# A token mixer at the end of an eight-stage kernel: its tile loop written out, its logits and exponentials one tile further ahead, its weights made in the attention before it

## The chip, the cores and the metric

The kernel runs on one core of a Trainium2 chip. A core has a matrix engine (TensorE, PE in the rows), a vector engine (DVE), a scalar engine (ACT), GpSimd (POOL) and a queue engine that starts transfers (SyncE, SP). They run side by side and wait for each other by counting semaphores: an instruction adds one to a named counter when it is done, and `wait_ge(counter, n)` holds an engine until the counter is at n. Each engine takes its instructions strictly in the order in which they were written. On-chip data lies in SBUF (128 partitions); matmul results lie in PSUM, in eight banks of 128 x 512 floats. The metric is device time in microseconds.

## What is computed

`x` (2048 rows of 128 features) goes through four pairs of a graph layer and a token layer, each added to `x` behind a layer norm. The change lies in the last pair:

```
# L3_gnn: attention over 2048 nodes, twice (positive and negative scores), joined and passed through elu
x = x + elu(concat(softmax(e, mask) @ h, -softmax(-e, mask) @ h) @ wtrans)        # h = layernorm(x)
# L3_ffn: "slices", 8 heads of 64
sw    = softmax_over_64(((h @ W_x.T + b_x per head) @ W_slice.T + b_slice) / temp)  # 2048 x 8 x 64
st    = (h @ W_fx.T + b_fx).T @ sw / sum_over_rows(sw)                              # 8 x 64 x 64
ot    = hydra(st)                                                                   # a small recurrence over 64 slices
x     = x + (sw @ ot) @ out_w.T + out_b
```

The kernel multiplies `W_x`, `W_slice` and the temperature into one 128 x 512 matrix (`logit_w`) and all biases into one row of 512 (`logit_c`), which is split into three bf16 parts (`c_parts`) and added by one matmul with ones.

## The kernel before, in words

Everything is written out by hand: each engine has its own program for each stage, and their order is the order of the code; no scheduler moves anything. Rows are held as 16 tiles of 128, in four chunks of four tiles.

**The last attention** (`gat_tensor`, `gat_scalar`, `gat_vector` with L = "L3"). It runs in eight segments, a chunk times a sign. For each segment and each of 16 source tiles j, ACT scales a row of exponentials (L514), DVE takes a minimum or maximum and multiplies with the adjacency (`weigh`, L578), and TensorE accumulates the result times the values in four matmuls of two passes each (L452). The buffer between DVE and TensorE has four slots (SLOTS). `spread_rise` (L426) prepares the next segment. Ahead of the first segment TensorE runs 12 idle matmuls (`warm`, L321), which only keep it busy. `attend` reads a finished segment, `add_rows` and `add_negative` add it to x (the two halves of elu), and the layer norm of the next stage follows chunk by chunk, in between the tiles of the next segment: `norm_stats` (L275, L278), a root (`norm_std` on ACT), `norm_vector` and `norm_scalar` for the rows, `norm_tensor` and `norm_turned` for the transposed rows `hT`. For the fourth chunk all this comes after the last segment, with 40 idle matmuls on TensorE.

**The slice weights** (`slice_weights_tensor`, L1562 and L1564; the first half of `slice_vector`, L1760 to L1789). Thirty-two small matmul passes make `logit_w` and `logit_c` in PSUM, DVE divides them by the temperature, splits the bias and clears five buffers. All of it waits until the rows of the attention are in x, because the destination lies where the adjacency was.

**The slice loop** (second half of `slice_tensor` and its fellows). For each of the 16 tiles of rows:

- TensorE makes the logits in two passes and adds the bias (L1586, L1587).
- DVE takes the maximum of each head (L1798) and subtracts it (L1800): `centred`.
- ACT takes the exponential (L1685).
- DVE sums by head (L1810) and takes the reciprocal (L1814).
- POOL multiplies (L1749) and adds the result to the running sum `s_acc` (L1753).
- TensorE accumulates rows times weights (L1596) and transposes the weights (L1600); ACT copies them out (L1707).

Three rounds of four tiles are a loop at run time (`Fori`), the last four are written out. [...] Counters in this loop have a credit of 2 added at the start, so that "two tiles back" can be waited for from the first tile on. The logits of tile i+2 stand ahead of the matmul of tile i on TensorE; the maximum of tile i+1 stands ahead of the sum of tile i on DVE. Exponentials, weights and logits have two buffers each.

**After the loop** come the column sums, a division, the recurrence and the last 128 matmul passes; nothing there is touched but the number of a PSUM bank. The transfers for that part are issued by SyncE when the attention's rows are in x.

## Time and profile before

| | us |
|---|---|
| median of 3 runs | 987.42 (984.93 to 990.68) |
| the profiled execution, device time | 988.26 |
| its span in the trace | 986.3 |
| TensorE busy | 909.3 (92%) |
| DVE busy | 704.6 (71%) |
| ACT busy | 583.0 (59%) |
| POOL busy | 191.5 (19%) |

The trace starts at 0; the last attention has its first matmul with weights at 735.98 and its last one ends before 858.9; the slice loop's tiles lie between about 874 and 930; the span ends at 986.3. The profiled execution is 0.84 us over the median, so durations summed from the trace are compared with 988.26 and then moved down by that.

### The profile page before, as it was taken

To read this page: it belongs to the slowest core of one execution; us is meant where nothing else is said; L and a number is where in the kernel's file an instruction comes from. 1 tells how busy PE (TensorE), PEld (TensorE's weight loads), DVE (VectorE), ACT (ScalarE), POOL (GpSimd) and SP (SyncE) were. 2 spreads that over 40 slices of the span, in tenths; PEclk is the share of its full clock that TensorE was granted. 3 is DMA by queue.
4 is the path that set the end of the run, shared out by engine and by line. 5 is a ranking of instruction groups with operands and counts; after the bars stand their busy time and mean duration, and the time that the engine had idled before them with its cause. 6 is when DMAs were issued, how large, how long until landed. Compare 5 with 4: busy or idle time off the path is not lost.

```text
span 986.3 us, 15836 instructions
## 1 busy us (share of the span) xinstructions
PE 909.3 (92%) x5667; PEld 736.5 (75%) x5667; DVE 704.6 (71%) x1422; ACT 583.0 (59%) x1004; POOL 191.5 (19%) x192
## 2 busy tenths in 40 slices
PE   5998999989988978978999999999999999978798
PEld 4998778869976545546668887778779999943467
DVE  3897699858977786763455677776558998867661
ACT  5886788657745443323127888888478777535330
POOL 3001122000013475632100121220000000027700
PEclk9999999999999997878999999999999999979999
DMA  9930343100000000010003111120000000040001
GB/s 193 213 63 1 102 161 107 44 1 1 2 1 1 1 1 1 1 27 18 1 1 113 64 65 64 65 86 34 1 2 1 2 1 2 1 168 0 1 1 44
DMA packets 29706, 40.74 MB, mean 41 GB/s; under 512 B 4704, under 2 KB 25840, under 8 KB 27312
## 3 DMA queue, kind: packets, MB, share of 16 engines
q1 hardware_dynamic: 21312, 31.38, 9.8%
q0 software_dynamic: 8320, 8.39, 5.2%
q8 instruction: 45, 0.74, 0.3%
q14 instruction: 29, 0.24, 0.1%
HBM read 46.97 MB, written 1.18 MB: 49 GB/s over the span
## 4 chain that ended last, share of the span: by engine, by line
PE 71%; DVE 13%; issue 6%; POOL 4%; ACT 3%; DMA 2%; DVEq 0%; POOLq 0%; SPq 0%; ACTq 0%
PE ps L719 25%; PE ps L452 22%; PE ps L1431 4%; PE ps L321 3%; DMA adjT<-in_adjT 2%; PE ps L1677 1%; DVE h_parts L847 1%; POOL big L1749 1%; PE ps L426 1%; DVE stats L275 1%; PE ps L1073 1%; PE ps L329 1%; DVE big L1281 1%; PE ps L749 1%; PE ps L745 1%
## 5 line engine op out<-in xcount | busy, mean ns | idle before, releaser
L452 PE MATMUL ps<-G,big 128*128 128x129 f32 x2048 | 234.6, 275 | 2.7 <-DVE big L578 2.6
L452 PEld LDWEIGHTS ps<-G,big 128*128 128x128 f32 x2048 | 231.1, 192 | 4.2 <-DVE big L578 3.5
L578 DVE SCALAR_TENSOR_TENSOR big<-big,F,adjT 128x512 f32<-128x512 f32 x256 | 184.3, 747 | 29.6 <-PE ps L452 7.8
L514 ACT ACTIVATE big<-ps,KF 128x512 f32<-128x512 f32 x256 | 157.9, 703 | 17.8 <-DVE big L578 14.4
L719 PE MATMUL ps<-h_parts,w_parts 128*128 128x512 f32 x576 | 163.4, 393 | 2.8 <-DVE h_parts L847 2.7
L719 PE MATMUL ps<-hT_parts,w_parts 128*128 128x512 f32 x576 | 164.1, 396 | 0.0
L847 DVE TENSOR_TENSOR h_parts<-big,h_parts 128x1024 fp32r<-128x1024 f32 x96 | 124.4, 1296 | 49.9 <-ACT h_parts L789 49.7
L784 ACT ACTIVATE big<-ps,b_T 128x512 f32<-128x512 f32 x192 | 131.4, 687 | 38.7 <-PE ps L719 38.6
L719 PEld LDWEIGHTS ps<-h_parts,w_parts 128*128 128x128 f32 x576 | 106.6, 188 | 30.0 <-DVE h_parts L847 5.9
L719 PEld LDWEIGHTS ps<-hT_parts,w_parts 128*128 128x128 f32 x576 | 109.8, 191 | 23.4
L789 ACT CAST h_parts<-big 128x1024 fp32r<-128x1024 f32 x96 | 100.8, 1050 | 4.6 <-ACT big L784 0.3
L321 PE MATMUL ps<-zeros 128*128 128x256 bf16 x662 | 83.5, 286 | 4.9 <-DVE x L1479 4.2
L321 PEld LDWEIGHTS ps<-zeros 128*128 128x128 bf16 x662 | 67.3, 103 | 18.9 <-DVE x L1479 4.6
L907 POOL CAST w_parts<-expert_in 128x256 fp32r<-128x256 f32 (+1 forms) x32 | 18.3, 572 | 307.1 <-PE ps L719 182.1
L1749 POOL TENSOR_TENSOR big<-big,s_rec 128x512 f32<-128x512 f32 x16 | 16.7, 1042 | 226.2 <-DVE s_rec L1814 226.1
L314 ACT ACTIVATE big<-x,shift,rstd 128x128 f32<-128x128 f32 x64 | 28.1, 486 | 33.2 <-DVE shift L303 33.2
L861 DVE TENSOR_TENSOR rows<-ps,big 128x512 f32<-128x512 f32 x56 | 38.5, 688 | 12.6 <-PE ps L719 12.1
L290 ACT ACTIVATE std<-mean_var 128x4 f32<-128x4 f32 x28 | 5.8, 206 | 67.0 <-DVE mean_var L278 66.7
L865 DVE TENSOR_TENSOR big<-big,rows 128x512 f32<-128x512 f32 x56 | 43.6, 779 | 1.9
L1431 PE MATMUL ps<-big,adjT 128*128 128x385 bf16 x256 | 43.3, 327 | 0.0
L909 POOL TENSOR_TENSOR w_parts<-expert_in,w_parts 128x256 fp32r<-128x256 f32 (+1 forms) x32 | 38.1, 1189 | 2.6
L334 ACT COPY hT<-ps 128x512 f32<-128x512 f32 x32 | 18.5, 580 | 33.8 <-PE ps L329 33.5
(303 smaller groups left out, 1196.8 us busy)
## 6 DMA issues: line engine op xcount, KB each, us to landing
big<-comb_L SPq DMA_DIRECT2D x16, 1024.0 KB, 4.8
adjT<-in_adjT POOLq DMA_DIRECT2D x8, 1024.0 KB, 31.0
expert_in<-in_L_ffn_W SPq DMA_DIRECT2D x16, 256.0 KB, 5.0
adjT<-in_L_hyinT SPq DMA_DIRECT2D x1, 2336.0 KB, 10.0
expert_in<-in_L_ffn_W SPq DMA_DIRECT2D x16, 128.0 KB, 4.5
x<-in_x SPq DMA_DIRECT2D x4, 256.0 KB, 4.7
adjT<-in_L_hyoutT SPq DMA_DIRECT2D x1, 1024.0 KB, 5.8
out<-x SPq DMA_DIRECT2D x4, 256.0 KB, 2.3
```

The lines of the kernel that those rows point to most:

```text
L321: pe.matmul(ps[:, bank, 0:256], zeros[:, 0:P], zeros[:, 0:256], start=True, stop=True)
L452: mm = pe.matmul(ps[:, b0 + i // 2, i % 2 * VC:(i % 2 + 1) * VC], PR[:, j % SLOTS, i * P:(i + 1) * P], G[:, sign, j, :], start=(j == 0 and ...
L514: act.activation(scaled[:, j % AHEAD, :], ps[:, 6 + k % 2, :], ACT.Identity, bias=0.0, scale=KF[:, sign, j:j + 1]).then_inc(S("scaled"), 1)
L578: dve.scalar_tensor_tensor(PR[:, j % SLOTS, :], scaled[:, j % AHEAD, :], F[:, sign, j:j + 1], adjT[:, j, c * 512:(c + 1) * 512], ALU.min i ...
L719: mm = pe.matmul(out, w[p], xs[q], start=first and step == 0, stop=last and step == 2, skip_group_check=True)
L784: act.activation(act_h[:, i % RING, :], ps[:, 4 + i % RING, :], ACT.Gelu if L == "L0" else ACT.Relu, bias=b1_T[L][:, e * HC[L] + k:e * HC[ ...
L789: act.copy(h_parts[:, 0, (i - 1) % RING:(i - 1) % RING + 2, :], act_h[:, (i - 1) % RING:(i - 1) % RING + 2, :])\
L847: dve.tensor_tensor(h_parts[:, 1, r:r + 2, :], act_h[:, r:r + 2, :], h_parts[:, 0, r:r + 2, :], ALU.subtract)\
L861: dve.tensor_tensor(y_mixed[:, c % 2, :], ps[:, c, :], row, ALU.mult).then_inc(S("prod"), 1)
L865: dve.tensor_tensor(out_T[:, c, :], out_T[:, c, :], y_mixed[:, c % 2, :], ALU.add)\
L909: pool.tensor_tensor(w_parts[:, s, w, 1, 0:H], raw, w_parts[:, s, w, 0, 0:H], ALU.subtract)\
L1431: mm = pe.matmul(ps[:, b, 0:PW], adjT[:, j, i * P:(i + 1) * P], sage_y[:, j, 0:PW], start=(j == 0), stop=(j == NT - 1))
```

## The change

Four things are changed; what is computed stays the same.

1. The slice weights are made at the start of the last attention. TensorE's 32 passes take the place of the 12 idle matmuls there, in banks 4 and 5. DVE's work on them is cut in three steps, behind the tiles j = 4, 7 and 10 of the first segment. `logit_w` and `logit_c` have moved out of the adjacency's memory.
2. The fourth chunk's rows are no longer finished after the attention. `add_rows`, `add_negative`, `norm_stats` and `norm_vector` stand in DVE's slice loop at tiles 0, 1, 3 and 5; the root is taken on POOL by a power (`norm_pool`) at tile 5; the transposes are at tile 7 on TensorE. The 40 idle matmuls are gone.
3. The slice loop is written out for all 16 tiles, and reads `hT` and the rows in place; the copies of `stage` are gone. Logits have four PSUM banks and TensorE makes those of tile i+3 ahead of the matmul of tile i; exponentials and weights have three buffers, and DVE centres tile i+2 ahead of the sum of tile i.
4. POOL clears three buffers (L1738 to L1740 of the new program) when the last attention matmul is done, which DVE did before; the running sum starts from tile 0's weights and isn't cleared.

The core of the diff (`...` stands where lines are left out; the removed lines are in the listing above):

```diff
         s_logit = big[:, o5:o5 + 1024].rearrange("p (b n) -> p b n", b=2)
-        s_exp = big[:, o5 + 1024:o5 + 2048].rearrange("p (b n) -> p b n", b=2)
...
-        s_acc = big[:, o5 + 3072:o5 + 3584]
-        s_hT = big[:, o5 + 3584:o5 + 4096].rearrange("p (i n) -> p i n", n=P)
-        s_h = big[:, o5 + 4096:o5 + 4608].rearrange("p (i d) -> p i d", d=D)
...
+        def rooted_by_pool(n, c):
+
+            return n == 4 or n == 7 and c == NG - 1
...
             spread_rise(*segments[0])
-            warm(pe, 0, 12)
+            if L == "L3":
+                slice_weights_tensor(pe)
...
+                    if L == "L3" and k == SEG0[L] and j in (4, 7, 10):
+                        slice_weights_vector(dve, (j - 4) // 3)
...
             attend(*segments[-1])
-            add_rows(NG - 1)
+            if L == "L3":
+                return
...
+            def logits(i):
+                if i % 4 == 0:
+                    hT_ready(pe, n, i // 4)
+                on_tile(pe, "s_sub", i - 4)
+                pe.matmul(ps[:, LOGITS[i % 4], :], hT[:, i * P:(i + 1) * P], logit_w, start=True, stop=False)
+                pe.matmul(ps[:, LOGITS[i % 4], :], ones_bf[:, :], c_parts[:, :], start=False, stop=True)\
...
+            pe.wait_ge(S("att_pos"), NG)
+            for i in range(3):
+                logits(i)
+            hT_ready(pe, n, NG - 2)
+            for w in range(0, SI, 256):
+                pe.matmul(ps[:, 4, w:w + 256], zeros[:, 0:P], zeros[:, 0:256], start=(w == 0), stop=False,
+                          skip_group_check=True)
+            pe.wait_ge(S("att_neg"), NG)
+            warm(pe, 2, 26)
+            for i in range(NT):
+                if i == 7:
+                    norm_tensor(pe, n, NG - 1, 5)
+                if i + 3 < NT:
+                    logits(i + 3)
+                on_tile(pe, "s_sw", i)
+                pe.matmul(ps[:, 4, :], h_all[:, i, :], s_sw[:, i % 3, :], start=False, stop=False,
+                          skip_group_check=True).then_inc(S("s_A"), 1)
+                on_tile(pe, "s_swT", i - 2)
+                for k in range(4):
+                    mm = pe.transpose(ps[:, 2 + i % 2, k * P:(k + 1) * P], s_sw[:, i % 3, k * P:(k + 1) * P],
...
+            def exps(i):
+                on_tile(act, "s_sub", i)
+                on_tile(act, "s_sw", i - 3)
+                act.activation(s_exp[:, i % 3, :], s_logit[:, i % 2, :], ACT.Exp).then_inc(S("s_exped"), 1)
+
+            exps(0)
+            exps(1)
+            for i in range(NT):
+                if i == 1:
+                    exponential(act, "L3", NG - 1)
+                if i + 2 < NT:
+                    exps(i + 2)
+                on_tile(act, "s_turned", i)
+                if i == 4:
+                    act.wait_ge(S("x_updates"), need["slice"])
+                act.copy(sw_T[:, :, i * P:(i + 1) * P],
+                         ps[:, 2 + i % 2, :].rearrange("p (k n) -> p k n", k=4)).then_inc(S("s_swT"), 1)
+                if i == 5:
+                    norm_scalar(act, n, NG - 1)
+                if i == 7:
+                    norm_turned(act, n, NG - 1, 5)
...
-                    pool.tensor_tensor(s_acc, s_acc, s_sw[:, b, :], ALU.add).then_inc(S("s_acc"), 1)
+            pool.wait_ge(S("weights_used"), NT * (SEG0["L3"] + 2 * NG))
+            pool.memset(block_o[:, :, :], 0.0).then_inc(S("y_block"), 1)
+            pool.memset(hc_raw[:, :, :], 0.0).then_inc(S("y_clear"), 1)
+            pool.memset(hy_mix, 0.0).then_inc(S("y_clear"), 1)
+            for i in range(NT):
+                if i == 5:
+                    norm_pool(pool, n, NG - 1)
+                on_tile(pool, "s_rec", i)
+                on_tile(pool, "s_turned", i - 3)
+                if i >= 3:
+                    pool.wait_ge(S("s_acc"), max(1, i - 3))
+                pool.tensor_tensor(by_head(s_sw[:, i % 3, :]), by_head(s_exp[:, i % 3, :]),
+                                   heads8(s_rec[:, i % 2, :], P, SG), ALU.mult).then_inc(S("s_sw"), 1)
+                if i:
+                    on_tile(pool, "s_sw", i)
+                    if i > 1:
...
+        def slice_weights_vector(dve, step):
+            if step == 0:
+                dve.wait_ge(S("logits_loaded"), later("logits_loaded", 16 * 5))
+                dve.tensor_scalar(temp_b, temp_b, 1e-6, None, ALU.max).then_inc(S("s_temp"), 1)
+                dve.memset(ones_bf[:, :], 1.0).then_inc(S("s_c_parts"), 1)
+                dve.memset(c_parts[:, :], 0.0).then_inc(S("s_c_parts"), 1)
+                dve.memset(ones[:, :], 1.0).then_inc(S("s_zeroed"), 1)
+                dve.wait_ge(S("s_temp"), later("s_temp", 1))
+                dve.reciprocal(temp_b, temp_b).then_inc(S("s_temp"), 1)
+            if step == 1:
+                dve.wait_ge(S("s_weights"), later("s_weights", 1))
+                dve.wait_ge(S("s_temp"), later("s_temp", 2))
+                dve.tensor_tensor(by_head(logit_w), by_head(ps[:, 4, :]), heads8(temp_b, P, SG), ALU.mult)\
+                    .then_inc(S("s_logit_w"), 1)
+                dve.tensor_tensor(by_head(logit_c), by_head(ps[:, 5, :]), bs_b.unsqueeze(1).to_broadcast([P, SH, SG]),
+                                  ALU.add).then_inc(S("s_bias_sum"), 1)
+            if step == 2:
...
+                    .then_inc(S("s_logit_w"), 1)
+                dve.wait_ge(S("s_logit_w"), 2)
...
+            def centred(i):
                 b = i % 2
-                on_tile(dve, g, "s_logits", i)
-                on_tile(dve, g, "s_exped", i - 2)
...
+            for i in range(NT):
+                if i + 2 < NT and i:
+                    centred(i + 2)
+                b = i % 2
+                on_tile(dve, "s_exped", i)
+                on_tile(dve, "s_rec", i - 2)
+                dve.tensor_reduce(s_sum[:, b, :], by_head(s_exp[:, i % 3, :]), AX.X, ALU.add)\
+                    .then_inc(S("s_summed"), 1)
+                on_tile(dve, "s_summed", i)
+                on_tile(dve, "s_sw", i - 2)
+                dve.reciprocal(s_rec[:, b, :], s_sum[:, b, :]).then_inc(S("s_rec"), 1)
+                if i == 0:
+                    centred(2)
+                    add_rows(dve, "L3", NG - 1)
+                if i == 1:
+                    add_negative(dve, "L3", NG - 1)
+                if i == 3:
+                    norm_stats(dve, n, NG - 1)
+                if i == 5:
+                    norm_vector(dve, n, NG - 1)
```

How the instructions stand. First DVE at the start of the last attention; L578 and L609 are the weighing of one tile, before and after. Before:

```order
L561 TENSOR_SCALAR rise_at<-scores,bound 128x16 [waits bound]
L565 TENSOR_SCALAR rise_at<-rise_at 128x16 [waits rise_cut]
L567 TENSOR_SCALAR s_rel<-scores,bound 128x16
L578 SCALAR_TENSOR_TENSOR big<-big,F,adjT 128x512 [waits weights_used,scaled,F]
L578 SCALAR_TENSOR_TENSOR big<-big,F,adjT 128x512 [waits weights_used,scaled] x19
L586 RECIPROCAL rowrec<-ps 128x4 [waits weights_used]
L593 TENSOR_TENSOR big<-ps,rowrec 128x512 [waits rowrec]
```

After:

```order
L609 SCALAR_TENSOR_TENSOR big<-big,F,adjT 128x512 [waits weights_used,scaled,F]
L609 SCALAR_TENSOR_TENSOR big<-big,F,adjT 128x512 [waits weights_used,scaled] x4
L1763 TENSOR_SCALAR expert_in<-expert_in 128x8 [waits gat_loaded]
L1764 MEMSET ones_bf 128x128
L1765 MEMSET c_parts 128x256
L1766 MEMSET ones 128x128
L1768 RECIPROCAL expert_in<-expert_in 128x8 [waits g_x_bias]
L609 SCALAR_TENSOR_TENSOR big<-big,F,adjT 128x512 [waits weights_used,scaled] x3
L1772 TENSOR_TENSOR expert_in<-ps,expert_in 128x512 [waits g_x_bias,g_x]
L1774 TENSOR_TENSOR top<-ps,expert_in 128x512
L609 SCALAR_TENSOR_TENSOR big<-big,F,adjT 128x512 [waits weights_used,scaled] x3
L1778 TENSOR_TENSOR top<-top,expert_in 128x512 [waits s_bias_sum]
```

Twenty weighings stood in one row; now five small operations stand behind the fifth of them, two behind the eighth, and five behind the eleventh, of which the first is shown. (Some counters serve twice: `gat_loaded` here counts the loads of the slice weights, `g_x` their matmuls.)

Next DVE at the end of the attention; L599 and L630 are its last subtraction. Before, down to the first two operations of the slice weights:

```order
L599 TENSOR_TENSOR big<-big 128x512 [waits att_neg]
L611 SCALAR_TENSOR_TENSOR x<-big,x 128x512 [waits att]
L622 SCALAR_TENSOR_TENSOR x<-big,x 128x512 [waits elu_sum,elu]
L275 BN_STATS stats<-x 128x6 [waits x_updates]
L275 BN_STATS stats<-x 128x6 x3
L278 BN_AGGR mean_var<-stats 128x2 [waits stats] x4
L301 RECIPROCAL rstd<-std 128x4 [waits std]
L303 SCALAR_TENSOR_TENSOR shift<-mean_var,rstd 128x4 [waits rstd]
L307 TENSOR_SCALAR big<-x,mean_var,rstd 128x128 [waits h_turned]
L307 TENSOR_SCALAR big<-x,mean_var,rstd 128x128
L1760 TENSOR_SCALAR expert_in<-expert_in 128x8 [waits gat_loaded]
L1761 MEMSET ones_bf 128x128
```

After, down to the first row addition (L556):

```order
L630 TENSOR_TENSOR big<-big 128x512 [waits att_neg]
L1797 TENSOR_REDUCE s_max<-ps 128x8 [waits s_logits]
L1801 TENSOR_TENSOR big<-ps,s_max 128x512 [waits s_maxed]
L1797 TENSOR_REDUCE s_max<-ps 128x8 [waits s_logits]
L1801 TENSOR_TENSOR big<-ps,s_max 128x512 [waits s_maxed]
L1812 TENSOR_REDUCE s_sum<-big 128x8 [waits s_exped]
L1816 RECIPROCAL s_rec<-s_sum 128x8 [waits s_summed]
L1797 TENSOR_REDUCE s_max<-ps 128x8 [waits s_sub,s_logits]
L1801 TENSOR_TENSOR big<-ps,s_max 128x512 [waits s_exped,s_maxed]
L556 SCALAR_TENSOR_TENSOR x<-big,x 128x512 [waits att]
```

The row additions and the norm stood between the subtraction and the slice weights; now the maximum of tile 0 (L1797) follows the subtraction, and the first row addition stands behind the third tile's centring.

Last, TensorE in one tile of the slice loop. Before, in the written-out part (logits, bias, matmul with the weights, transposes):

```order
L1586 MATMUL ps<-adjT,big 128x512 [waits s_sub,s_stagedT]
L1587 MATMUL ps<-c_parts,ones_bf 128x512
L1596 MATMUL ps<-big 128x512 [waits s_staged,s_sw]
L1600 MATMUL ps<-ident,big 128x128 [waits s_swT]
L1600 MATMUL ps<-ident,big 128x128 x3
```

After:

```order
L1586 MATMUL ps<-expert_in,hT 128x512 [waits s_sub]
L1587 MATMUL ps<-c_parts,ones_bf 128x512
L1605 MATMUL ps<-big 128x512 [waits s_sw]
L1609 MATMUL ps<-ident,big 128x128 [waits s_swT]
L1609 MATMUL ps<-ident,big 128x128 x3
```

The five rows are in the same order; the logits belong to the tile three ahead of that of the matmul, where they belonged to the tile two ahead. On DVE the maximum, the difference, the sum and the reciprocal keep their order too, with the centring two tiles ahead of the sum and not one.

## Rows read from the trace of the kernel before

**Rows 1.** The page's chain that ended last, shares by engine.

```profile
PE 71%; DVE 13%; issue 6%; POOL 4%; ACT 3%; DMA 2%; DVEq 0%; POOLq 0%; SPq 0%; ACTq 0%
```

**Rows 2.** Chain of waits, 859 to 882: start us, us, what.

```profile
859.83 0.70 DVE big L599
...
874.03 2.04 PE ps L1586 x2
...
881.22 1.05 POOL big L1749
```

**Rows 3.** Timeline, two tiles of the loop: start us, us, engine, line, operation.

```profile
897.00 1.04 POOL L1749 TENSOR_TENSOR big<-big,s_rec 128x512 f32<-128x512 f32 x1 [0.74 <-DVE s_rec L1814]
...
898.10 1.12 PE L1596 MATMUL ps<-big 128*128 128x512 f32 x2 [0.57 <-POOL big L1749]
...
899.50 1.02 PE L1586 MATMUL ps<-adjT,big 128*128 128x512 f32 x2
...
900.78 0.69 DVE L1798 TENSOR_REDUCE s_max<-ps 128x8 f32<-128x512 f32 x1 [0.96 <-PE ps L1587]
...
902.11 0.68 DVE L1810 TENSOR_REDUCE s_sum<-big 128x8 f32<-128x512 f32 x1
...
902.82 0.20 DVE L1814 RECIPROCAL s_rec<-s_sum 128x8 f32<-128x8 f32 x1
...
903.10 1.04 POOL L1749 TENSOR_TENSOR big<-big,s_rec 128x512 f32<-128x512 f32 x1 [0.83 <-DVE s_rec L1814]
```

**Rows 4.** Timeline: idle matmuls ahead of the loop, multiplies of tiles 1, 14, 15.

```profile
878.37 3.00 PE L321 MATMUL ps<-zeros 128*128 128x256 bf16 x26
...
884.81 1.04 POOL L1749 TENSOR_TENSOR big<-big,s_rec 128x512 f32<-128x512 f32 x1 [1.13 <-DVE s_rec L1814]
...
924.73 1.04 POOL L1749 TENSOR_TENSOR big<-big,s_rec 128x512 f32<-128x512 f32 x1 [0.94 <-DVE s_rec L1814]
...
927.07 1.05 POOL L1749 TENSOR_TENSOR big<-big,s_rec 128x512 f32<-128x512 f32 x1
```

**Rows 5.** Windows, TensorE: stretch, its us, busy (x), granted clock, DMA share, GB/s.

```profile
881.20:929.50 48.30, 39.74 (x140) 1.00 0.00 0
```

**Rows 6.** Groups by line: POOL's power and the addition before it.

```profile
L285 POOL TENSOR_TENSOR rstd<-std,power 128x4 f32<-128x4 f32 x4 | 4.1, 1030 | 0.3
...
L283 POOL TENSOR_SCALAR std<-mean_var 128x4 f32<-128x4 f32 x4 | 1.1, 285 | 12.4 <-DVE mean_var L278 12.4
```

**Rows 7.** DMA issues: the largest load, KB, us to landing.

```profile
adjT<-in_L_hyinT SPq DMA_DIRECT2D x1, 2336.0 KB, 10.0
```

**Rows 8.** Timeline, POOL in an earlier stage.

```profile
395.90 4.65 POOL L1205 TENSOR_TENSOR big<-big,small_in 128x256 f32<-128x256 f32 x1 [2.35 <-DVE rows L1354]
```

**Rows 9.** Timeline at the start of the last attention.

```profile
733.93 1.30 PEld L321 LDWEIGHTS ps<-zeros 128*128 128x128 bf16 x12
...
735.08 4.07 DVE L578 SCALAR_TENSOR_TENSOR big<-big,F,adjT 128x512 f32<-128x512 f32 x6 [1.71 <-issue]
...
735.98 2.02 PE L452 MATMUL ps<-G,big 128*128 128x129 f32 x16 [0.46 <-DVE big L578]
...
738.73 14.46 PE L452 MATMUL ps<-G,big 128*128 128x129 f32 x128
```

**Rows 10.** Timeline, the slice weights where they were.

```profile
864.61 0.27 DVE L1762 MEMSET c_parts<- 128x256 uint32 x1
...
865.11 1.86 PEld L1562 LDWEIGHTS ps<-expert_in 64*128 64x128 f32 x16
...
866.89 2.47 PEld L1564 LDWEIGHTS ps<-expert_in 64*128 64x128 f32 x16
...
869.59 0.69 DVE L1768 TENSOR_TENSOR adjT<-ps,expert_in 128x512 f32<-128x512 f32 x1 [4.47 <-PE ps L1564]
...
873.25 0.68 DVE L1783 TENSOR_TENSOR c_parts<-c_rest,c_parts 1x512 bf16<-1x512 f32 x1
```

**Rows 11.** Windows, TensorE, one microsecond.

```profile
868.00:869.00 1.00, 1.00 (x7) 0.53 1.10 395
```

More of the change, by code:

```diff
@@ L298, in norm_vector @@
             tiles = slice(4 * c, 4 * c + 4)
-            if n != 4:
+            if not rooted_by_pool(n, c):
                 dve.wait_ge(S("std"), NG * n + c + 1)
@@ L432, in gat_tensor @@
             spread_rise(*segments[0])
-            warm(pe, 0, 12)
+            if L == "L3":
+                slice_weights_tensor(pe)
+            else:
+                warm(pe, 0, 12)
             for k, c, sign in segments:
@@ L537, in gat_scalar, with add_rows, add_negative @@
                 hT_high(act, n + 1, NG - 1)
+        def add_rows(dve, L, c):
+            tiles = slice(4 * c, 4 * c + 4)
+            at = {"L0": 0, "L1": NG, "L3": 2 * NG}[L] + c + 1
+            dve.wait_ge(S("att"), at)
+            if L == "L1":
+                dve.tensor_tensor(x[:, tiles, :], x[:, tiles, :], att[:, c % 2, :, :], ALU.add)\
+                    .then_inc(S("x_updates"), 1)
+            else:
+                dve.scalar_tensor_tensor(x[:, tiles, :], att[:, c % 2, :, :], 0.0, x[:, tiles, :],
+                                         ALU.max, ALU.add).then_inc(S("elu_sum"), 1)
+        def add_negative(dve, L, c):
+            if L == "L1":
+                return
+            tiles = slice(4 * c, 4 * c + 4)
+            at = {"L0": 0, "L3": NG}[L] + c + 1
+            dve.wait_ge(S("elu"), at)
+            dve.wait_ge(S("elu_sum"), at)
+            dve.scalar_tensor_tensor(x[:, tiles, :], elu[:, c % 2, :, :], 1.0, x[:, tiles, :],
+                                     ALU.min, ALU.add).then_inc(S("x_updates"), 1)
         def gat_vector(dve, L, n):
@@ L1696, in slice_scalar @@
-            hT_ready(act, n)
-            act.wait_ge(S("h_rows"), 8 * (n + 1))
-            act.wait_ge(S("h_rows_act"), 8 * (n + 1))
-            for i in range(4):
-                stage(0, i, True)
-            def body(g, last):
-                for i in range(4):
-                    if not (last and i == 3):
-                        exps(g, i + 1)
-                    on_tile(act, g, "s_turned", i)
-                    act.copy(sw_T[:, :, bass.ds(g * 512 + i * P, P)],
-                             ps[:, 3 + i % 2, :].rearrange("p (k n) -> p k n", k=4)).then_inc(S("s_swT"), 1)
-                    if not last:
-                        stage(g, i + 4, False)
@@ L1966, in program @@
         CREDITS |= {name: 2 for name in CHUNKS}
-        CREDITS |= {name: 2 for name in TILES}
         @block.gpsimd
@@ L2059, in _ @@
             for s in STAGES:
-                if s == "slice":
-                    slice_weights_tensor(pe, need[s])
                 if s[:3] == "gnn":
```

215 lines of the change are left out of this document (61 added, 154 removed).

## The prediction

> **What bounds the kernel now.** I read the shares of the chain of waits first. They name TensorE for 71% of the span, the vector engine for 13% and GpSimd for 4% [rows 1], so most of the kernel is bound by matmuls that this change leaves alone. What matters is the stretch that it rewrites: from the last attention matmul to the last of the 16 tiles of the slice loop. I read that stretch as the chain in order of time, then as the timeline.
>
> The chain crosses the handoff in this way: the last subtraction of the attention starts at 859.83, the first logits matmul only at 874.03, and the first tile's weights are normalised on GpSimd at 881.22 [rows 2]. In those 21 us the kernel adds the last chunk's rows, normalises and transposes them, makes the slice weights, splits the bias and clears buffers, one after the other.
>
> The loop then has a fixed rhythm. I follow one tile's multiply on GpSimd to that of the tile two later [rows 3]: multiply 897.00, the matmul with its result 898.10, the next logits 899.50 (behind four transposes), their maximum 900.78, the sum 902.11, the reciprocal 902.82, the multiply 903.10. That is 6.10 for two tiles. The parts are 1.10 + 1.40 + 1.28 + 1.33 + 0.71 + 0.28. Seven multiplies lie between tile 1 at 884.81 and tile 15 at 927.07, where six steps of 6.10 and one of 5.67 lie [rows 4]. No engine is full: TensorE is busy 39.74 of 48.30 us there, at a granted clock of 1.00 [rows 5]. A multiply and an add on GpSimd take 2.34 when nothing else holds them (924.73 to 927.07, where no logits are left to make) [rows 4]. So the loop is bound by a ring through four engines, and the first question is whether the new order opens that ring.
>
> **The ring in the new order.** Before, TensorE in tile i makes the logits of i+2 and the vector engine takes the maximum of i+1 ahead of its sum of i. Now they are i+3 and i+2. Both have moved by one, so the distance between them is what it was. In the new order the multiply of tile i lets TensorE do its matmul and transposes, and only then the logits of i+4, which stand next in its order. The vector engine must take the maximum and the difference of i+4 before it gets to the sum of i+2, and that sum leads to the multiply of i+2. The ring has the same members over the same two tiles. The third bank of exponentials frees the scalar engine, which is no member. I therefore keep 6.10 for two tiles. The lower bound of a pair is 2 x 2.34 = 4.68, GpSimd alone; the upper bound I leave at 6.10 but for the clock (below).
>
> **The handoff.** In the new order nothing stands between the last subtraction (859.83, done at 860.49 with its signal) and the first maximum, since the first three logits run on TensorE right behind the attention and are ready by 859.9. From there two maxima and differences at 1.33 each, one sum 0.71 and the reciprocal with its signal 0.28 [rows 3] give 3.65: the multiply of tile 0 is at 864.1 instead of 881.2. Tile 1 is what the odd half of the ring starts from. TensorE has three pairs of logits (3 x 1.09), a clearing of 0.2 and 26 idle matmuls of 3.0 [rows 4] from 858.6, so it starts tile 3's logits at 865.1, and they are seen at 866.4. Then 1.33 + 0.71 + 0.28: tile 1's multiply comes at 868.7, where it was at 884.81 [rows 4]. That is 16.1 earlier. The rows of the last chunk (two operations of about 0.7, statistics of 1.15, two row scalings) now stand between tiles on the vector engine. They fall largely into its waits for logits, about 0.8 a tile, and where they don't they push tiles 2 and 4, in the half of the ring that is ahead. The root has moved to GpSimd: 1.03 for the power and 0.28 for the sum before it [rows 6], with the gap 1.4, behind tile 4's add and ahead of tile 5's multiply. Tile 5 is in the late half; it has 0.3 to spare, so this costs 1.1 (bounds 0 and 1.4).
>
> Tile 15's multiply: 868.7 + 6 x 6.10 (to tile 13) + 1.1 + 2 x 2.34 (three tiles without logits now, two before) = 911.1. Before: 927.07. **Gain 16.0.** What follows, the norms and the small recurrence, keeps its order and its durations.
>
> The three clearings moved to GpSimd have no row of their own; taken as long as an add or not at all they end between 858.9 and 862.7, before its first multiply at 864.1, so they cost 0 either way. The first add of the running sum is gone, and it stood on no waited path. The 32 staging copies leave the scalar engine, which waits for TensorE anyway. The loads of the last stage start when the rows are updated, now at about 870 and not 862; the largest lands in 10.0 [rows 7] and is needed after the loop, so there are 20 us of cover.
>
> By a rule of the Trainium skill (SBUF — State Buffer, Who interferes with whom), a vector instruction with two SBUF inputs and a GpSimd instruction that reads SBUF exclude each other, each for its whole length. In the trace a GpSimd multiply of 128x256 took 4.65 while the vector engine ran such instructions [rows 8], half the size of one that takes 1.04 in this loop [rows 3], which agrees. The maxima, differences and sums have one SBUF input at most, but the two row additions have two. By that rule they would meet a multiply or an add once each, and the sum would be up to 1 to 2 us worse.
>
> **The price in the attention.** The slice weights are made where 12 idle matmuls filled TensorE's wait for the first attention weights. Those began at 733.93 (weight load) and the attention's matmuls at 735.98 [rows 9]. Sixteen of the small passes take 1.86, the second sixteen 2.47 where the clock fell in their course [rows 10]. At full clock 32 take 3.72, so the attention starts at 737.8: **1.8 late** (2.4 by the second row).
>
> The vector engine gets three packets behind tiles 4, 7 and 10 of the first segment: five small ones (the largest memset 0.27 [rows 10], together 1.0), 1.3 (two of 0.69), and 3.0 (from the end of 870.9 to 873.9, five in a row [rows 10]). It weighs a tile in 0.68 (six in 4.07) and TensorE uses one in 0.90 (16 in 14.46) [rows 9]; at most four tiles lie between them. TensorE is through with tile 3 at about 742.2 and so frees tile 7. Then the vector engine needs 0.4 for signals, 0.68, 1.3, 3 x 0.68, 3.0 and 0.75 for tile 11: ready at 750.4. TensorE wants it after seven tiles, at 748.5: **1.9 late**. The bounds are 0, if its lead swallows all, and 5.3, if nothing does. TensorE is never idle in the rest of this attention, so both delays last: 3.7 (bounds 1.8 and 7.7).
>
> **Sum.** 16.0 - 3.7 = 12.3. The profiled execution took 988.26 (span 986.3), so it would take 976.0. It lies 0.84 above the median of the runs, 987.42, so I forecast **975.1**, with 973 to 977.5 for this case alone.
>
> **Rivals.**
> 1. *The forecast*, ring of 6.10 kept, clock kept: 975.1. Chance 0.58.
> 2. *The clock falls at the start of the attention.* In the old place the granted clock was 0.53 from 868 to 869 [rows 11], in the middle of just these small matmuls with a mostly idle engine before them, and stayed at half (1.2 GHz of 2.4) until TensorE had worked without a break from 874.0 to about 878. Now the same matmuls follow a stretch of small work, in place of idle ones that kept the clock. Against it: the stretch before was at full clock, and eight full-width passes stand ahead. Price: about 4 us at half rate lose 2.0; if it falls while the small ones still run, 4.0. Time 977 to 979. Chance 0.28.
> 3. *The ring opens* and GpSimd bounds the loop. For it: exponentials two tiles ahead. Against it: the order above. From 868.7, 14 x 2.34 + 1.4 puts tile 15 at 902.9, gain 24.2, less 3.7: 967. Chance 0.07.
> 4. *Slower: the loop runs at half clock.* Its place is the ring; of 6.10, 2.4 are matmul time that doubles (two passes of logits took 2.04 at half clock [rows 2], 1.02 at full [rows 3]). Seven pairs cost 16.8: 992. It decides from 12.3 / 2.4, five pairs or 10 tiles on, at half clock. For it: three more gaps in TensorE's early tiles. Against it: the old loop, as sparse, kept 1.00 throughout. Chance 0.03.
> The rest, 0.04, is lesser surprises of both signs.
>
> **Range and chances.** 970 to 980.5 holds the first two, the port conflict and the attention bounds up to about 5 above the forecast's own. About 0.5% (5 us) is what a measurement of this kernel can tell from no change. Faster by more than that: rivals 1 to 3 and most of the rest, 0.94; within it 0.03; slower 0.03.
>
> **What would show it.** The multiply of tile 0 is 5 to 6 us behind the last attention matmul, not 22. The multiplies of tiles 7, 9, 11 and 13 are 6.1 apart, with the vector engine's maximum still waiting for logits. In the attention's first segment TensorE waits about 2 us once, for tile 11, and its matmuls start 1.8 later. If multiplies come every 2.4 us, my reading of the ring is wrong; if the maximum never waits for logits, likewise. If the first segment shows no wait, my count of the vector engine's lead is. A clock under 1.00 between 734 and 745 is rival 2.

## The result and the profile after

The changed kernel takes 982.7 us in the median of 9 runs (979.49 to 986.15), the kernel before 986.26 beside it (984.55 to 990.68): a ratio of 0.9946, with a 95% interval of 0.9928 to 0.9963. By the medians the gain is 3.6 us where 12.3 were forecast; the ratio, taken of the same runs, would make it 5.3 (3.6 to 7.1). 982.7 lies above the range of 970 to 980.5. A gain under 5 us is what the forecast called no change, with a chance of 0.03. The profiled execution took 986.15 (span 984.3), 3.4 more than the median and the most of the nine runs.

The chain of the page, beside [rows 1]: TensorE up from 71% to 72%, GpSimd from 4% to 6%, the vector engine down from 13% to 11%.

```profile
PE 72%; DVE 11%; issue 6%; POOL 6%; ACT 3%; DMA 2%; POOLq 0%; SPq 0%; DVEq 0%; ACTq 0%
```

To compare executions whose earlier stages differ by a few microseconds, I cut each into three lengths: the **attention**, from the start of its first weight spread (L428, L426 before) to the end of its last matmul; the **loop**, from there to the last tile's multiply on GpSimd (L1748); and the **tail**, from there to the end of the span.

| | attention | first multiply | loop | tail | sum |
|---|---|---|---|---|---|
| before | 125.80 | +22.37 | 68.22 | 59.2 | 253.2 |
| after | 134.37 | +5.22 | 53.88 | 62.1 | 250.4 |
| forecast for after | 129.5 | +5.5 | 52.5 | 59.2 | 241.2 |

**The loop** came near the forecast: 14.3 shorter, where about 16 were expected. The chain of waits after (start us, us, what), beside [rows 2, 3]: idle matmuls, then tile 1's multiply at 878.01, 9.7 behind the last attention matmul; later 6.09 from one multiply to that of two tiles on, 902.91 to 909.00.

```profile
871.73 2.84 PE ps L323 x26
...
878.01 1.05 POOL big L1748
...
902.91 1.04 POOL big L1748
...
909.00 1.04 POOL big L1748
```

The vector engine's timeline shows what closes the ring: the maximum of a tile waits for TensorE's logits, 2.17 at 900.58, where TensorE has the last chunk's transposes ahead of the logits, and 1.48 at 906.68, where it hasn't. The rows before those are the second row addition (L567) and the norm of the last chunk (L305, L309), with the same norm operations of an earlier chunk on top for comparison; more on them below.

```profile
718.62 0.16 DVE L305 SCALAR_TENSOR_TENSOR shift<-mean_var,rstd 128x4 f32<-128x4 f32 x1
718.70 0.60 DVE L309 TENSOR_SCALAR big<-x,mean_var,rstd 128x128 f32<-128x128 f32 x2
...
878.13 1.47 DVE L567 SCALAR_TENSOR_TENSOR x<-big,x 128x512 f32<-128x512 f32 x1 [0.20 <-ACT big L475]
...
891.67 1.00 DVE L305 SCALAR_TENSOR_TENSOR shift<-mean_var,rstd 128x4 f32<-128x4 f32 x1 [1.45 <-POOL rstd L287]
892.60 1.55 DVE L309 TENSOR_SCALAR big<-x,mean_var,rstd 128x128 f32<-128x128 f32 x2
...
900.58 0.69 DVE L1797 TENSOR_REDUCE s_max<-ps 128x8 f32<-128x512 f32 x1 [2.17 <-PE ps L1587]
...
906.68 0.69 DVE L1797 TENSOR_REDUCE s_max<-ps 128x8 f32<-128x512 f32 x1 [1.48 <-PE ps L1587]
```

**The attention** did not come as forecast. TensorE's timeline at its start, beside [rows 9]: the 32 narrow passes (L1572, L1574) take 6.3 until the first attention matmul (L457) at 741.31, 7.4 behind the spread where it was 2.9. That matmul's group then takes 3.81 where it took 2.02, and at 756.13 TensorE waits 1.56 for the vector engine.

```profile
733.93 1.16 PE L428 MATMUL ps<-ident,Rcol 128*128 128x128 f32 x8 [0.79 <-ACT Rcol L507]
735.01 2.95 PE L1572 MATMUL ps<-expert_in 64*128 64x64 f32 x16
737.76 3.62 PE L1574 MATMUL ps<-expert_in 64*128 64x64 f32 x16
741.31 3.81 PE L457 MATMUL ps<-G,big 128*128 128x129 f32 x16
...
756.13 4.06 PE L457 MATMUL ps<-G,big 128*128 128x129 f32 x34 [1.56 <-DVE big L609]
```

The windows say why (the stretch, its us, then busy time of PE, PEld, DVE, ACT and POOL, granted clock, DMA share, GB/s): the clock fell within the first microsecond of the passes, to 0.50 (1.2 GHz of 2.4), and came back ten microseconds later. In the tail it fell again, 938 to 944, where the kernel before kept 1.00.

```profile
735.00:736.00 1.00, 1.00 (x9) 0.99 (x9) 0.04 (x1) 0.83 (x2) 0.00 (x0) 0.92 0.00 0
736.00:746.00 10.00, 10.00 (x48) 9.88 (x48) 4.88 (x11) 6.90 (x12) 0.00 (x0) 0.50 0.01 2
746.00:747.00 1.00, 1.00 (x10) 1.00 (x10) 0.00 (x0) 0.69 (x1) 0.00 (x0) 0.96 0.00 0
...
938.00:944.00 6.00, 6.00 (x29) 4.21 (x29) 2.80 (x10) 1.81 (x3) 0.00 (x0) 0.50 0.01 3
```

### The profile page after: what moved, and what is told of

Same layout as the page of the kernel before. It is cut to its first block, busy times and chain, and to the rows that moved or that the text cites. A ratio compares the mean times of both kernels' runs of the same rounds, so it can differ in the third digit from the quotient of the medians.

```text
span 984.3 us, 15506 instructions
## 1 busy us (share of the span) xinstructions
PE 907.5 (92%) x5615; PEld 740.5 (75%) x5615; DVE 702.2 (71%) x1417; ACT 574.4 (58%) x969; POOL 194.2 (20%) x196
## 4 chain that ended last, share of the span: by engine, by line
PE 72%; DVE 11%; issue 6%; POOL 6%; ACT 3%; DMA 2%; POOLq 0%; SPq 0%; DVEq 0%; ACTq 0%
PE ps L731 25%; PE ps L457 22%; PE ps L1443 4%; PE ps L323 3%; DMA adjT<-in_adjT 2%; POOL big L1754 2%; PE ps L1682 1%; PE ps L428 1%; DVE h_parts L859 1%; PE ps L761 1%; PE ps L1085 1%; POOL big L1217 1%; PE ps L757 1%; DVE stats L273 1%; POOL big L1748 1%
## 5 line engine op out<-in xcount | busy, mean ns | idle before, releaser
L457 PE MATMUL ps<-G,big 128*128 128x129 f32 x2048 | 236.6, 276 | 3.9 <-DVE big L609 3.7
L457 PEld LDWEIGHTS ps<-G,big 128*128 128x128 f32 x2048 | 232.8, 193 | 5.4 <-DVE big L609 5.3
L609 DVE SCALAR_TENSOR_TENSOR big<-big,F,adjT 128x512 f32<-128x512 f32 x256 | 183.6, 747 | 34.1 <-PE ps L457 14.1
L323 PE MATMUL ps<-zeros 128*128 128x256 bf16 x610 | 77.4, 287 | 4.9 <-DVE x L1491 4.2
L323 PEld LDWEIGHTS ps<-zeros 128*128 128x128 bf16 x610 | 62.2, 103 | 17.5 <-DVE x L1491 4.6
L1738 POOL MEMSET adjT<- 128x512 f32 x1 | 0.5, 524 | 202.7 <-PE ps L457 202.7
```

Of the source, the lines that this page charges most:

```text
L323: pe.matmul(ps[:, bank, 0:256], zeros[:, 0:P], zeros[:, 0:256], start=True, stop=True)
L457: mm = pe.matmul(ps[:, b0 + i // 2, i % 2 * VC:(i % 2 + 1) * VC], PR[:, j % SLOTS, i * P:(i + 1) * P], G[:, sign, j, :], start=(j == 0 and ...
L609: dve.scalar_tensor_tensor(PR[:, j % SLOTS, :], scaled[:, j % AHEAD, :], F[:, sign, j:j + 1], adjT[:, j, c * 512:(c + 1) * 512], ALU.min i ...
```

## The experiments

Theory 1: the narrow passes take TensorE's clock down. Theory 2: the vector engine's packets cost the stall at tile 11. Theory 4: the ring kept its length because both leads moved by one. All kernels below are edits of the changed kernel; "time" is a median, and the ratio is to runs of the kernel before on the same chip: experiments 1 to 4 and 9 to 12 on one (medians of before 986.07 and 987.22), 5 to 8 on another (987.63). The three lengths are those of each kernel's profiled execution.

| | attention | loop | tail | time | ratio to before (95%) |
|---|---|---|---|---|---|
| after | 134.37 | 53.88 | 62.1 | 982.7 | 0.9946 (0.9928-0.9963) |
| 1 no slice passes | 127.61 | 53.90 | 62.1 | 975.75 | 0.9872 (0.9849-0.9896) |
| 2 idle between | 141.75 | 53.88 | 59.3 | 991.76 | 1.0048 (1.0031-1.0065) |
| 3 vector steps apart | 132.53 | 55.58 | 59.2 | 982.73 | 0.9950 (0.9925-0.9974) |
| 4 logits four ahead | 132.73 | 47.95 | 59.2 | 974.8 | 0.9881 (0.9854-0.9907) |
| 5 passes in norm stage | 125.79 | 55.56 | 62.1 | 981.33 | 0.9930 (0.9906-0.9953) |
| 6 both 5 and 4 | 125.78 | 48.01 | 59.2 | 971.85 | 0.9847 (0.9814-0.9881) |
| 7 full-height passes | 129.20 | 53.88 | 59.2 | 978.45 | 0.9922 (0.9895-0.9949) |
| 8 idle ahead | 134.05 | 53.90 | 59.2 | 981.52 | 0.9931 (0.9897-0.9965) |
| 9 paired passes | 127.59 | 53.91 | 59.3 | 977.46 | 0.9907 (0.9883-0.9931) |
| 10 four ahead, norm later | 132.73 | 46.17 | 62.1 | 974.24 | 0.9883 (0.9856-0.9911) |
| 11 all | 125.78 | 46.17 | 59.2 | 966.57 | 0.9810 (0.9766-0.9853) |

**1. The passes out, the idle matmuls back.**

```
-            for h in range(SH): pe.matmul(ps[:, 4, ...], wx_h[:, h, :], ws_T, ...)
-            for h in range(SH): mm = pe.matmul(ps[:, 5, ...], bx_T[:, h:h + 1]..., ws_T, ...)
+            for _ in range(6):
+                for b in range(4, 6):
+                    mm = pe.matmul(ps[:, b, 0:256], zeros[:, 0:P], zeros[:, 0:256], ...)
```

> The 32 narrow slice-weight matmuls in front of the attention give way to the 12 idle matmuls that stood there before the change; the vector engine's steps stay. This leaves the slice weights out (what the vector engine reads in their place is zero). Theory 1, the narrow passes take the clock down: the granted clock stays at 1.00 from 735 to 747, the first attention matmul comes 2.9 after the weight spread (7.4 now), and the 2.4 that the attention's first tiles lose at half clock come back; the vector engine's burst costs about 0.8 more, because TensorE no longer starts late. 982.7 - 4.5 - 2.4 + 0.8 = 976.6. Rival, the clock falls there whatever TensorE does, because of the small work ahead of it: half clock again from about 736, only the shorter work is won, about 3 us: 979.5.

Its timeline and windows:

```profile
731.72 1.47 PE L1574 MATMUL ps<-zeros 128*128 128x256 bf16 x12
733.65 2.02 PE L457 MATMUL ps<-G,big 128*128 128x129 f32 x16 [0.46 <-DVE big L609]
...
746.17 4.06 PE L457 MATMUL ps<-G,big 128*128 128x129 f32 x34 [1.56 <-DVE big L609]
```

```profile
732.00:744.00 12.00, 11.54 (x104) 11.19 (x102) 10.92 (x21) 11.12 (x19) 0.00 (x0) 1.00 0.00 1
```

The clock stayed at 1.00 and the attention was 6.76 shorter; the stall for the vector engine stayed, no larger. The time, 975.75, is near what Theory 1 gave (976.6), and the slowest of its six runs (976.82) lies below the fastest of the changed kernel (979.49). Beside the kernel before, with the clock at 1.00 in both, the attention is 1.81 longer (127.61 to 125.80): that is the price of the vector engine's three packets alone.

**2. An idle matmul between any two passes.** The edit is `warm(pe, 0, 1)` behind each.

> One idle 128x256 matmul behind each narrow pass but the last (31 of them, 0.107 us each at full clock, 3.3 in all). Theory 1, the clock falls because the narrow passes leave most of the array unused: with the idle ones between, it stays at 1.00 to 747, the passes take 3.7 + 3.3 = 7.0 in place of 6.3, and 2.4 come back in the attention: 982.7 + 0.7 - 2.4 = 981.0. Rival, it falls for another reason (the wait ahead of the passes): everything there runs at half, 6.6 more: 989.

```profile
736.00:737.00 1.00, 1.00 (x6) 0.70 (x6) 0.16 (x1) 0.95 (x2) 0.00 (x0) 0.84 0.00 0
737.00:750.00 13.00, 13.00 (x42) 8.37 (x42) 2.58 (x4) 6.09 (x11) 0.00 (x0) 0.50 0.00 1
```

The clock fell 0.8 us after the first pass, as without them, and all ran at half: 991.76. My form of Theory 1, that idle matmuls beside the passes would hold the clock, was wrong. What else could bring it down, the thin microseconds ahead or the passes themselves, experiments 7 and 8 take apart.

**3. The vector engine's steps apart.** Nine single steps at places of their own in the first four segments, in place of three packets.

```
-                    if L == "L3" and k == SEG0[L] and j in (4, 7, 10):
+        WEIGHT_STEPS = [(0, 4), (0, 6), (0, 9), (0, 13), (1, 7), (1, 11), (1, 15), (2, 14), (3, 10)]
+                    if L == "L3" and (k - SEG0[L], j) in WEIGHT_STEPS:
```

> The vector engine's weight arithmetic one instruction at a time, three or more tiles apart, over the attention's first four segments, in place of three packets in the first. Theory: the stall of 1.6 to 1.9 us of TensorE at tile 11 goes and nothing takes its place, since each single step of 0.7 fits into the 0.22 per tile that the vector engine is ahead: 982.7 - 1.8 = 980.9. Rival, the lead is never made up again in such a tight stretch, and the stall is only spread: 982.7.

```profile
743.62 14.63 PE L457 MATMUL ps<-G,big 128*128 128x129 f32 x128
```

128 instructions in a row without a wait: the stall is gone, and the attention is 1.84 shorter than after, with the clock down for 10.2 us in both. The median doesn't show it (982.73; the 12 runs go from 975.25 to 985.25), because 1.8 us is less than what the clock gives and takes elsewhere from run to run: here it stood at half for some 3 us in the loop (55.58 long).

**4. The ring opened.**

```
+            logits(3)
-            warm(pe, 2, 26)
+            warm(pe, 2, 16)
...
-                if i + 3 < NT:
-                    logits(i + 3)
+                if i + 4 < NT:
+                    logits(i + 4)
```

(and the scalar engine's copy of the last transposed chunk ahead of tile 7's, since TensorE asks for it a tile sooner)

> TensorE makes the logits of the tile four on and not three, ahead of tile i's own matmul; the vector engine stays at two ahead. Theory 4, the ring over two tiles held because both leads had moved by one: now it spans three tiles (6.1 / 3 = 2.03 each) and TensorE itself is the bound, 0.96 + 0.50 + 1.02 = 2.48 a tile. From tile 1 on 11 x 2.48 + 3 x 2.34 + 1.4 for the norm is 35.7 where 44.2 stand now: 8.5 less, 974.2, with multiplies 2.4 to 2.6 apart. Rival, GpSimd or the vector engine with their signals hold the pace at about 3.05 a tile whatever TensorE does: multiplies still 6.1 per two, 982.7.

GpSimd's timeline (multiply L1749, add L1755):

```profile
887.30 1.32 POOL L1755 TENSOR_TENSOR big<-big 128x512 f32<-128x512 f32 x1
890.94 1.04 POOL L1749 TENSOR_TENSOR big<-big,s_rec 128x512 f32<-128x512 f32 x1 [2.32 <-DVE s_rec L1817]
...
895.63 1.04 POOL L1749 TENSOR_TENSOR big<-big,s_rec 128x512 f32<-128x512 f32 x1
896.76 1.27 POOL L1755 TENSOR_TENSOR big<-big 128x512 f32<-128x512 f32 x1
897.99 1.04 POOL L1749 TENSOR_TENSOR big<-big,s_rec 128x512 f32<-128x512 f32 x1
```

One lead was made longer, and multiplies came 2.36 apart, back to back with the adds: GpSimd is the bound, not TensorE with my 2.48. The loop is 5.9 shorter and not 8.5; the largest part of what is missing is that tile 6 still waits 2.32 behind the norm. The reading of the ring in the forecast is shown by this: lead for lead it was kept, one more lead opened it. That the median of 974.8 came so near the 974.2 expected is luck: in the two profiles the rest of the difference is the clock's, in the attention (132.73 for 134.37) and in the tail (59.2 for 62.1), which this edit doesn't touch. The attention shows how much the same passes can cost:

```profile
735.00:740.00 5.00, 5.00 (x24) 4.88 (x24) 1.16 (x2) 4.69 (x9) 0.00 (x0) 0.50 0.01 3
...
741.00:742.00 1.00, 1.00 (x11) 1.00 (x11) 1.00 (x6) 0.69 (x1) 0.00 (x0) 1.00 0.00 0
```

Here the clock fell at 734.1 and was back at 740.9, 6.8 us later; after the change it was down for 10.2. The passes cost 5.1 here (132.73 to the 127.61 of experiment 1), and 6.8 there. Of the other profiles with the passes in that place, 8 and 10 had it down for 6.8, 3 for 10.2 and 2, where idle matmuls lengthen the stretch, for 17. What decides between them isn't shown.

**5 and 6. The passes where 28 idle matmuls stood, in the attention's norm stage**, the vector engine's steps in its waits there; in 6 the logits four ahead as well.

```
-                    warm(pe, 0, 28)
+                    slice_weights_tensor(pe)      # into banks 6 and 7
+                    warm(pe, 0, 4)
...
-                slice_weights_tensor(pe)
+            warm(pe, 0, 12)
```

> The 32 narrow slice-weight matmuls run where 28 idle ones fill TensorE's wait at the start of the last attention's norm stage, the 12 idle ones stand ahead of the attention again, and the vector engine does its weight arithmetic in the norm stage's own waits (2.0 and 6.0 us there). Theory: the attention from weight spread to its last matmul goes back from 134.37 to about 125.8, and the norm stage takes 0 to 2.5 more: 982.7 - 8.6 = 974.1, at most 976.6. Rival: the narrow passes take the clock down wherever they stand, and the norm stage then runs some 10 us at half: about 5 more, 979.

> As the one before, and the logits four tiles ahead. The two gains lie in different stretches and add up: attention 125.8, loop 47.95 behind its end (53.88 after the change), 974.1 - 5.9 = 968.2, up to 970.7 if the norm stage pays 2.5. Rival: what one wins the clock takes back in the loop or the tail, and it stays near 974.

The timeline and windows of 5:

```profile
717.68 3.67 PE L1579 MATMUL ps<-expert_in 64*128 64x64 f32 x16
721.14 3.62 PE L1581 MATMUL ps<-expert_in 64*128 64x64 f32 x16
```

```profile
718.00:726.00 8.00, 8.00 (x39) 7.70 (x39) 6.17 (x41) 2.06 (x6) 0.00 (x0) 0.50 0.01 2
```

The attention was whole again (125.79), and the price moved: a fall of the clock that stands there without the passes too, 3 to 7 us long, now lasted from 717.4 to 727.6. From the last 8x128 matmuls of the stage before to the weight spread it is 24.13 (24.03 in 6), where the changed kernel has 20.54 and experiments 4, 7 and 9 have 21.7. Net 5.0 by these lengths; the median shows 1.4 (981.33), with half a clock in loop and tail of its profile. In 6, beside 4, 6.95 less the 2.3 to 3.6 of the norm stage was due, and 2.95 came by the medians.

**7 and 8. Height, or what stands ahead.** In 7 the 32 passes contract over the 128 rows of the identity and keep 64 columns; in 8 `warm(pe, 0, 12)` stands ahead of the passes as they were.

> The 32 small matmuls keep their number and their 64 columns but contract over all 128 partitions (over the identity, in place of 64 partitions of weights). This leaves the slice weights out (the logits are made from pieces of the identity). Theory 1a, the half-used array of the 64-partition passes lowers the clock: now it stays at 1.00, the first attention matmul comes 5.4 after the weight spread (7.4 now), the attention is 130.1 long, 978.4. Rival 1b, it is the shortness of the passes (64 columns) and not their height: half clock from about 1 us after their start as now, 982.7.

> The 12 idle matmuls back in their place, and the narrow passes behind them. Theory 1, the passes themselves lower the clock: it falls while they run, 1.3 later than now, and the whole is 1.3 slower: 984.0. Rival, TensorE's sparse microseconds ahead of them (731 to 734) are needed as well, and 1.3 of full work between gives them a start: the clock stays at 1.00, first attention matmul 6.1 after the spread, attention 130.8, 979.1.

Timeline and windows of 7:

```profile
729.77 1.90 PE L1572 MATMUL ps<-ident 128*128 128x64 f32 x16
731.50 1.95 PE L1574 MATMUL ps<-ident 128*128 128x64 f32 x16
733.29 2.00 PE L457 MATMUL ps<-G,big 128*128 128x129 f32 x16
```

```profile
730.00:736.00 6.00, 6.00 (x55) 6.00 (x55) 4.23 (x11) 5.98 (x11) 0.00 (x0) 1.00 0.01 3
```

And of 8:

```profile
739.53 2.42 PE L1573 MATMUL ps<-expert_in 64*128 64x64 f32 x16
741.88 3.81 PE L456 MATMUL ps<-G,big 128*128 128x129 f32 x16
```

```profile
738.00:740.00 2.00, 2.00 (x21) 2.00 (x19) 2.00 (x4) 2.00 (x5) 0.00 (x0) 1.00 0.03 8
740.00:742.00 2.00, 2.00 (x15) 1.88 (x14) 0.07 (x1) 2.00 (x5) 0.00 (x0) 0.71 0.00 0
742.00:746.00 4.00, 4.00 (x19) 4.00 (x20) 1.64 (x7) 2.27 (x4) 0.00 (x0) 0.50 0.00 0
```

As many passes, as short, at the same place, but over 128 partitions: the clock stayed at 1.00 (rival 1b falls, 1a stands). With the 12 idle matmuls ahead it fell all the same, only later, 3.1 us after the first pass. So the half-height passes bring it down. Whether the idle ones delay the fall is open: without them it came 0.8 (after, 2) to 1.7 us (10) behind the first pass, and in the old place [rows 10, 11], behind idle matmuls and a wait, 2.9. The attention of 8 wasn't 1.3 longer than after, as expected, but 0.3 shorter (134.05), because the clock was down for 6.8 and not 10.2.

The medians (978.45 and 981.52) have intervals too wide to part them; the verdict rests on the windows, and the profile of 7 is the fastest of its ten runs (972.97, the slowest 984.82), so that a fall in one of the others isn't excluded. Its passes also multiply pieces of the identity and not the weights. Experiment 9, with the real weights at full height, answers both, though with 8 passes of 128 columns in place of 32 of 64.

**9. The passes paired.** Two heads' weights over one another, the slice weights twice in a block diagonal: 8 matmuls of 128x128 for 32.

```
+            for q in range(4):
+                pe.matmul(ps[:, 4, q * P:(q + 1) * P], wx_h[:, q, :], ws_T, ...)
+            for q in range(4):
+                mm = pe.matmul(ps[:, 5, q * P:(q + 1) * P], bx_T[:, q:q + 1].to_broadcast([P, P]), ws_T, ...)
```

> The 32 half-height passes become 8 full ones: two heads' weights stand over one another in the 128 partitions and the slice weights in a block diagonal, so that a matmul contracts over 128 and writes 128 columns. They are 16 instructions of the form that takes 1.16 for eight ahead of them: 2.2 us where 12 idle ones took 1.47. Theory 1a: the clock stays at 1.00, the first attention matmul comes 3.3 after the weight spread (7.4 after the change, 2.9 before it), the attention is 125.8 + 0.3 + 1.6 (the vector engine's burst) = 127.7 long, and the time 982.7 - 6.7 = 976.0. Rival: the clock falls there all the same, about 4 us more: 980.

The first attention matmul came 2.93 after the spread, as before the change: the passes cost nothing, since they end as the first attention weights are ready. The clock stayed at 1.00 there, and the attention is 127.59, the burst alone above 125.8. All six runs (974.97 to 977.9) lie below the fastest of the changed kernel. The time, 977.46, is 1.0% under the kernel before by its median and 0.93% by its ratio, where the changed kernel is 0.54% under.

**10. The norm a tile later**, on top of 4 (`if i == 5` becomes `if i == 6` on the vector and scalar engines, TensorE's transposes go behind tile 7).

> The logits four ahead, as in the fourth experiment, and the vector engine's part of the last chunk's norm one tile later, so that it doesn't wait 1.7 for GpSimd's root, nor work beside GpSimd's multiply. Theory: of the 4.1 in which the vector engine takes nothing for the ring, 1.7 of waiting and up to 1.7 of slowed work go; the loop takes 45.6 to 46.6 behind the attention in place of 47.95: 974.8 - 1.9 = 972.9. Rival: the row scalings only meet the next multiply, and nothing is won: 47.95.

```profile
885.81 0.66 DVE L305 SCALAR_TENSOR_TENSOR shift<-mean_var,rstd 128x4 f32<-128x4 f32 x1
886.39 1.54 DVE L309 TENSOR_SCALAR big<-x,mean_var,rstd 128x128 f32<-128x128 f32 x2
```

The wait for the root is gone, and the loop 1.78 shorter (46.17). The two row scalings still took 1.54 beside GpSimd's add, 0.60 elsewhere: that half of the theory is wrong. The median moved by 0.6, within its uncertainty; this profile has half a clock in the tail.

**11. All of it:** 9, 3, 4 and 10 together.

> All of it: paired passes, the vector engine's weight steps apart, logits four ahead, the norm one tile later. The terms lie in different places and add up: attention 126.1 (134.37), loop 46.1 (53.88), tail 59.2: 982.7 - 8.3 - 7.8 = 966.6. Rival: part of it is taken back by the clock elsewhere, as after the passes were moved to the norm stage: 970.

```profile
733.71 1.06 PE L1574 MATMUL ps<-expert_in 128*128 128x128 f32 x8
734.60 1.06 PE L1576 MATMUL ps<-expert_in 128*128 128x128 f32 x8
735.64 2.02 PE L457 MATMUL ps<-G,big 128*128 128x129 f32 x16
737.50 1.06 PE L428 MATMUL ps<-ident,Rcol 128*128 128x128 f32 x8
738.39 14.46 PE L457 MATMUL ps<-G,big 128*128 128x129 f32 x128
```

An attention of 125.78, the length of before, and a loop of 46.17: 966.57, to 966.6 expected. The lengths are what was expected, to 0.3; that the median agrees to a tenth is luck, with six runs from 959.85 to 973.05. It beats both kernels: the one before by 1.9% (1.5 to 2.3), the changed one by 16.1 us by the medians, some 13 by the two ratios.

**12. The kernel before once more**, for the clock in its tail.

> The kernel before the change once more, for the clock in its last 60 us. Theory: the fall to half clock there (4 us later for it in the changed kernel's profile) follows from the new loop's thin last tiles, and this kernel shows none: 59.2 from the last multiply to the end at 1.00. Rival: it comes and goes in any of these kernels, and may show here, 62.1.

```profile
930.00:946.00 16.00, 14.66 (x112) 10.76 (x110) 11.17 (x35) 3.62 (x7) 1.27 (x1) 1.00 0.00 1
```

None: 59.2, as in the first profile. Attention (125.78) and loop (68.22) repeat to 0.02. Of the twelve profiles with the new loop, four have a tail of 62.1 (after, 1, 5, 10), and two a loop that is 1.7 longer (3, 5). One of the four has the opened ring (10), so it isn't the ring of two tiles; whether it is the new loop at all two profiles of before don't settle. That stays open.

## Why the prediction was wrong

- **Bound and ring: right.** The ring of 6.10 held where nothing else stood in it, with the maximum waiting for logits; experiment 4 shows that the lead decides it. The rival of an open ring was a kernel that the change did not make.
- **Handoff: right.** First multiply +5.22 (5.5 forecast), tile 1 at +9.7 (10.1).
- **The norm: mis-sized.** Forecast 1.1, from GpSimd's own time; from tile 1 to tile 13 the multiplies took 39.5 where six rings of 6.10 are 36.6, so it was 2.9. The root on GpSimd is 1.3 of it (tiles 3 to 5). What I didn't count is that the vector engine stands behind the root too, 1.0 (tiles 5 to 7): 1.45 idle, then 1.00 and 1.55 for work of 0.16 and 0.60, beside GpSimd's multiply and add. Nor did I count the transposes on TensorE, 0.5 (tiles 7 to 9). This split is read off the trace; only experiment 10 tests a part of it. By the Trainium skill (SBUF — State Buffer, Who interferes with whom) a `tensor_scalar`, too, can take the port pair that the vector engine shares with GpSimd, when its operands allow it, and one then blocks the other for its whole length. The trace agrees, 1.55 to 0.60. I looked for the conflict at the row additions alone, and there it came once: the second took 1.47 for 0.68 and the add beside it 1.59 for 1.27, which cost the odd tiles only 0.1 and not the 1 to 2 allowed for it. The loop is 53.88, not 52.5, since tile 1 came 0.4 early.
- **The vector engine's burst: right.** 1.9 forecast, 1.81 by experiment 1 beside the kernel before (and by 9 beside 11), 1.84 by experiment 3.
- **The 32 passes: the step that failed.** "At full clock 32 take 3.72, so the attention starts at 737.8: 1.8 late." It started 4.5 late by the spread, and nearly 5 us of attention matmuls at half rate cost 2.3 more: the term is 6.76 by experiment 1 and not 1.8, and 5.1 even in the profiles where the clock was back sooner (4, 10). What failed is the premise of full clock: these passes bring the clock down themselves. This was my rival 2, at 0.28, and its price, 2 to 4 beyond the forecast, was too small for this profile as well: it was 5.0, because the clock fell not in the middle but in the first microsecond. The rows of before had shown the same passes at half clock in their old place [rows 10, 11]. I took the idle engine ahead of them there for the cause. Experiments 7, 8 and 9 show that in the new place it was the passes; the old place no run takes apart. Their place was changed, their form was not.
- **The tail:** a fall that I gave no term, 2.9 in the profiled execution.

The sum in the profile: 12.0 by the three lengths, less 4.9 for the attention, 1.4 for the loop and 2.9 for the tail, leaves 2.8 (253.2 to 250.4). It is 12.0 and not 12.3 because the forecast took the end of the attention as 858.6 (858.85 in the trace). Another 0.9 went ahead of the weight spread (733.93 for 733.05), in stages that the change leaves alone. The medians say 3.6; how many of their runs have the fall in the tail, or the shorter one in the attention, isn't known.

## What to carry to other kernels

A filler may not be a neutral place: before putting real matmuls where idle ones stand, look at the granted clock where the same matmuls ran before, and look at their form as well as at their surroundings. Half-height matmuls that share an operand can be stacked in pairs with that operand in a block diagonal; here that removed both the time they cost and their effect on the clock. When a lead is made longer on two engines at once, follow one tile round: a ring opens only when one member gets further ahead of the others.

## What the runs showed of the hardware

- 32 fp32 matmuls with 64 rows and 64 columns took the granted clock from 1.00 to 0.50, with TensorE busy throughout, in all six profiles that have them ahead of the attention (after, 2, 3, 4, 8, 10), at a cost of 5.1 to 6.8 us against 12 idle matmuls (4, after); in the norm stage (5, 6) a fall of 3 to 7 us, which is there with idle matmuls too, was some 10 long; 32 with 128 rows and 64 columns did not (7, one profile), nor did 8 with 128 by 128 (9, 11).
- Idle 128x256 bf16 matmuls one to one between them did not hold the clock (2: 0.50 from 0.8 us behind the first pass, for 17 us), and 12 ahead of them did not either (8: from 3.1 us on).
- Two row scalings on the vector engine took 1.55 us beside a GpSimd add and 0.60 without one; a two-input operation of 128x512 took 1.47 for 0.68.
- Runs of one kernel (experiment 3) spread over 10 us (975.25 to 985.25), the faster with a mean granted clock of 0.968, the slower with 0.953; in profiles of different kernels the same code has a fall or none (tail 62.1 or 59.2): a gain under 2 us is read from a stretch of the trace, not from the median.
